# Tanh in place of Silu, and another order for the last two feed-forwards, in a fused attention and mixture-of-experts kernel

**Profile.** The page is one execution under the profiler, slowest core; times in us unless marked ns, Lnnn a source line. Parts: engine busy times, 40 slices in busy tenths (PEclk is TensorE's granted clock), DMA queues, the critical chain, the costliest instruction groups (busy, mean ns, idle before and its releaser), DMA issues. The chain is left out here.

```text
span 735.2 us, 11855 instructions
## 1 busy us (share of the span) xinstructions
PE 553.4 (75%) x4251; PEld 321.8 (44%) x4251; DVE 469.7 (64%) x1072; ACT 324.2 (44%) x486; POOL 267.0 (36%) x330
## 2 busy tenths in 40 slices
PE   2499999876887767562675876597886888776987
PEld 1277778754566656340231232234332343222544
DVE  2488485575657757579776878356875756871342
ACT  1023663514426566210253545154653548767432
POOL 3003767875400000436472345623553240020523
PEclk9799999976979989875596589589895899999989
DMA  9960511343346768344153104611035200102100
GB/s 265 305 177 29 183 59 54 98 114 128 99 79 141 200 148 215 102 72 70 36 115 66 32 25 87 135 17 46 4 64 108 30 17 31 34 5 37 29 29 29
DMA packets 92796, 64.60 MB, mean 88 GB/s; under 512 B 44081, under 2 KB 86723, under 8 KB 91779
## 3 DMA queue, kind: packets, MB, share of 16 engines
q1 hardware_dynamic: 87827, 54.78, 30.8%
q0 software_dynamic: 4096, 8.69, 4.4%
q10 hardware_dynamic: 816, 0.39, 0.5%
HBM read 31.00 MB, written 20.19 MB: 70 GB/s over the span
## 5 line engine op out<-in xcount | busy, mean ns | idle before, releaser
L1899 DVE TENSOR_REDUCE M<-ps 128x2 f32<-128x512 f32 x256 | 163.7, 683 | 59.1 <-PE ps L1141 58.3
L1080 ACT ACTIVATE RW<-ps 128x1024 f32<-128x1024 f32 x128 | 128.2, 1026 | 148.8 <-PE ps L1141 148.6
L1141 PE MATMUL ps<-RS 128*128 128x128 f16 (+3 forms) x912 | 91.9, 259 | 27.4 <-issue 13.5
L1141 PEld LDWEIGHTS ps<-RS 128*128 128x128 f16 (+1 forms) x912 | 78.2, 125 | 41.4 <-issue 24.4
L1141 PE MATMUL ps<-RW,Vs 128*32 128x256 f32 x1024 | 81.5, 444 | 9.0 <-ACT wqkvo L1100 7.3
L1141 PE MATMUL ps<-RS,RW 48*128 48x256 bf16 (+1 forms) x448 | 57.9, 309 | 23.6 <-DVE M L1899 16.0
L916 POOL DMA_INDIRECT RW<-expert_scratch,pos x32 | 31.0, 970 | 113.1 <-DMA expert_scratch<-RS 104.0
L958 POOL TENSOR_TENSOR RS<-RS,RW 128x512 f16<-128x512 f32 x32 | 36.7, 1157 | 61.2 <-ACT RW L1126 61.2
L1141 PE MATMUL ps<-tmp,xrow 48*128 48x256 bf16 x256 | 31.1, 327 | 31.8 <-DVE M L1899 25.6
L1141 PEld LDWEIGHTS ps<-RS,RW 48*128 48x128 bf16 (+1 forms) x448 | 30.6, 104 | 51.4 <-DVE M L1899 23.2
L1141 PE MATMUL ps<-RW,RS 50*128 50x512 bf16 (+1 forms) x224 | 42.0, 364 | 8.3 <-DVE RS L1736 2.5
(11 more groups left out here) (244 smaller groups left out, 970.1 us busy)
## 6 DMA issues: line engine op xcount, KB each, us to landing
expert_scratch<-RS SPq DMA_DIRECT2D x24, 256.0 KB, 2.9
RW<-in_wg SPq DMA_DIRECT2D x6, 384.0 KB, 6.3
RW<-in_wu SPq DMA_DIRECT2D x6, 384.0 KB, 6.0
RW<-in_w SPq DMA_DIRECT2D x3, 768.0 KB, 7.3
q_scratch<-RS SPq DMA_DIRECT2D x12, 192.0 KB, 2.4
acc<-in_x SPq DMA_DIRECT2D x4, 512.0 KB, 7.5
RS<-in_ctxT SPq DMA_DIRECT2D x8, 256.0 KB, 4.7
RS<-in_ctx SPq DMA_DIRECT2D x4, 512.0 KB, 5.4
```

The lines of the kernel that those rows point to most:

```text
L1080: act.activation(PT[:, k, :, :].rearrange("p i k -> p (i k)"), tile("st", n, 2), ACT.Exp, scale=float(HD) ** -0.5)\
L1141: return pe.matmul(out, lhsT, rhs, start=first, stop=last)
L1899: dve.tensor_reduce(M[:, 2 * p + kv // 2, at:at + 2], tile("smax", 2 * n + i).rearrange("p (a b) -> p a b", a=2), AX.X, ALU.max).then_inc( ...
```

**Old kernel.**

| | before |
|---|---|
| median of 3 runs | 743.77 us (738.08 to 744.44) |
| the profiled execution's own time | 736.97 us |
| its span in the profile | 735.2 us |
| busy share of the span: TensorE, VectorE, ScalarE, GpSimd | 75%, 64%, 44%, 36% |
| mean granted TensorE clock | 0.863 |
| feed-forward on ScalarE: 32 Silu (688 ns), 3 table loads for them | first at 482.1 us |

**Computes.**

```python
x = x + L0_xattn(layernorm(x), ctx)
x = x + L0_ffn(layernorm(x))        # 16 routed experts, 2 chosen for each row, 2 shared ones
x = x + L1_xattn(layernorm(x), ctx) # 16 heads of size 8, 4 key/value heads, sequence of 256
x = x + L1_ffn(layernorm(x))

def L1_ffn(x, W_up, W_gate, W_down):   # 256 -> 1024 -> 256
    wu, wg, wd = ternary_quant(W_up), ternary_quant(W_gate), ternary_quant(W_down)
    # ternary_quant(w): scale = mean(|w|) + 1e-8; clip(round(w / scale), -1, 1) * scale
    up   = einsum('bsd,ed->bse', x, wu)
    gate = einsum('bsd,ed->bse', x, wg)
    return einsum('bse,de->bsd', silu(up) * gate, wd)
```

**Change tried.** Silu(up) = up/2 x (1 + tanh(up/2)): ScalarE now takes the tanh, and VectorE adds one and multiplies by up4 from PSUM in an operation of its own ahead of the one with gate4; the constants follow, and the constant 0.25 takes the place of a per-partition scale. The third group's transposes and its first four slices are put among the last attention tiles (flush), in the PSUM banks that the maxima have left. The last group's feed-forward is done in two runs of two batches (256 columns each), the first without waiting for the other pair's output projection and layer norm, which are placed after its fifth slice; each has its own down4 and store. The low half on GpSimd is placed with the product instead of with the matmuls. The same tanh form is used for all four groups.

```diff
+RUNS = [(g, 0, GB) for g in range(NG - 1)] + [(NG - 1, 0, 2), (NG - 1, 2, 2)]
+
+
+def run_of(m):
+
+    return m // 2 if m < 2 * (NG - 1) else m - (NG - 1)
+
+
+def columns(r):
+
+    return slice(RUNS[r][1] * P, (RUNS[r][1] + RUNS[r][2]) * P)
...
+def flush(s, n):
+
+    e = EB * (NG - 2)
+    return {(STEPS, 0): [("xt4", NG - 2)], (STEPS, 1): [("ffn", e)], (STEPS, 2): [("ffn", e + 1), ("prod", e)],
+            (STEPS, 3): [("ffn", e + 2), ("prod", e + 1)], (STEPS + 1, 1): [("ffn", e + 3), ("prod", e + 2)]}.get((s, n), [])
...
+            p += flush(s, n)
+    g, r = NG - 1, NG - 2
+    e = EB * r
+    p += [("pv", 2 * STEPS - 2), ("pv", 2 * STEPS - 1), ("take", STEPS - 1)]
+    p += [("ffn", e + 4), ("prod", e + 3), ("ffn", e + 5), ("prod", e + 4), ("o1", 2 * g), ("o1s", 2 * g), ("inv", 2 * g + 1)]
+    p += [("ffn", e + 6), ("prod", e + 5), ("rows4", r + 1), ("ffn", e + 7), ("prod", e + 6), ("prod", e + 7), ("nd", 2 * g + 1)]
+    p += [("down4", 2 * g - 2), ("xt4", r + 1), ("down4", 2 * g - 1), ("down4s", r)]
+    for r in (r + 1, r + 2):
+        e = EB * r
+        if r == len(RUNS) - 1:
+            p += [("xt4", r)]
+        p += [("ffn", e)]
+        for n in range(e + 1, e + EB):
+            p += [("ffn", n), ("prod", n - 1)]
+            if r < len(RUNS) - 1 and n == e + 4:
+                p += [("o1", 2 * g + 1), ("o1s", 2 * g + 1), ("rows4", r + 1)]
+        p += [("prod", e + EB - 1), ("down4", r + g), ("down4s", r)]
...
+def feed_ring(r):
+
+    return "st" if r < NG - 2 else "max" if r == NG - 2 else "main"
...
+        return [("xt4", m, feed_ring(n), 1, 1) for m in two]
     if what == "ffn":
-        return [("up4", n, "st", 1, 1), ("gate4", n, "st", 1, 1)]
+        return [(m, n, feed_ring(n // EB), 1, 1) for m in ("up4", "gate4")]
     if what == "down4":
-        return [("down4", n, "st", 1, 2)]
+        return [("down4", n, "st" if run_of(n) < NG - 1 else "main", 1, 2)]
...
-            def down4(g):
-                sp.wait_ge(*empty("down4", 2 * g + 1))
-                sp.dma_start(a["out"][GB * g:GB * g + GB].rearrange("b s d -> s b d"), acc[:, GB * g:GB * g + GB, :]).then_inc(stored, 16)
+            def down4(r):
+                g, j, count = RUNS[r]
+                t = GB * g + j
+                sp.wait_ge(*empty("down4", (t + count) // 2 - 1))
+                sp.dma_start(a["out"][t:t + count].rearrange("b s d -> s b d"), acc[:, t:t + count, :]).then_inc(stored, 16)
...
-                e = n % EB
+                r, e = divmod(n, EB)
+                cols = columns(r)
                 pool.wait_ge(h_hi, n + 1)
-                if e == 0 and n:
-                    pool.wait_ge(*full("down4", 2 * (n // EB) - 1))
-                pool.tensor_tensor(hlo[:, e, :], h_sb[:, e % 2, :], hhi[:, e, :], ALU.subtract).then_inc(h_lo, 1)
+                if e == 0 and 0 < r < NG:
+                    pool.wait_ge(*full("down4", 2 * r - 1))
+                pool.tensor_tensor(hlo[:, e, cols], h_sb[:, e % 2, cols], hhi[:, e, cols], ALU.subtract).then_inc(h_lo, 1)
...
-                    act.wait_ge(ffn_consts, 7)
+                    act.wait_ge(ffn_consts, 4)
                 if n >= 2:
                     act.wait_ge(*empty("gate4", n - 2))
-                act.activation(s_sb[:, e % 2, :], tile("up4", n), ACT.Silu, scale=ffn_c[:, 0:1]).then_inc(emptied["up4"], 1)
+                act.activation(s_sb[:, e % 2, cols], tile("up4", n)[:, cols], ACT.Tanh, scale=ffn_c[:, 0:1]).then_inc(bent, 1)
...
-                act.activation(hhi[:, e, :], h_sb[:, e % 2, :], ACT.Copy).then_inc(h_hi, 1)
+                if e == 0 and 0 < r < NG:
+                    act.wait_ge(*full("down4", 2 * r - 1))
+                act.activation(hhi[:, e, cols], h_sb[:, e % 2, cols], ACT.Copy).then_inc(h_hi, 1)
...
-                        pe.wait_ge(*empty("xt4", 2 * g + 1))
+                        pe.wait_ge(*empty("xt4", 2 * r + 1))
                         if n == 0:
-                            pe.wait_ge(ffn_consts, 7)
+                            pe.wait_ge(ffn_consts, 4)
                     for m, x in enumerate((xhi, xlo)):
                         for d in range(DB):
-                            i = mm(tile(stage, n), tern[k][:, d * DE + e * P:d * DE + (e + 1) * P], x[:, d, :],
+                            i = mm(tile(stage, n)[:, cols], tern[k][:, d * DE + e * P:d * DE + (e + 1) * P], x[:, d, cols],
                                    m == 0 and d == 0, m == 1 and d == 1)
...
-                step(1, dve.tensor_scalar(ffn_c[:, 0:1], wscale[:, 0:1], -1.0, None, ALU.mult))
-                step(2, dve.reciprocal(ffn_c[:, 2:3], ffn_c[:, 0:1]))
-                step(3, dve.tensor_scalar(ffn_c[:, 1:2], ffn_c[:, 2:3], 0.5, None, ALU.mult))
-                step(4, dve.tensor_tensor(ffn_c[:, 2:3], wscale[:, 1:2], wscale[:, 2:3], ALU.mult))
-                step(5, dve.tensor_tensor(ffn_c[:, 3:4], ffn_c[:, 0:1], ffn_c[:, 2:3], ALU.mult))
-                step(6, dve.tensor_scalar(ffn_c[:, 2:3], ffn_c[:, 3:4], 2.0, None, ALU.mult))
+                step(1, dve.tensor_scalar(ffn_c[:, 0:1], wscale[:, 0:1], -0.5, None, ALU.mult))
+                step(2, dve.tensor_tensor(ffn_c[:, 1:2], wscale[:, 1:2], wscale[:, 2:3], ALU.mult))
+                step(3, dve.tensor_tensor(ffn_c[:, 2:3], ffn_c[:, 0:1], ffn_c[:, 1:2], ALU.mult))
                 dve.wait_ge(tern_done, 3 * QUARTERS)
-                dve.tensor_copy(ffn_c[:, 3:4], ffn_c[:, 2:3]).then_inc(ffn_consts, 1)
+                dve.tensor_scalar(ffn_c[:, 3:4], ffn_c[:, 2:3], 4.0, None, ALU.mult).then_inc(ffn_consts, 1)
...
+                dve.wait_ge(bent, n + 1)
+                dve.scalar_tensor_tensor(out=s_sb[:, e % 2, cols], in0=s_sb[:, e % 2, cols], scalar=1.0, in1=tile("up4", n)[:, cols],
+                                         op0=ALU.add, op1=ALU.mult).then_inc(emptied["up4"], 1)
                 dve.wait_ge(*full("gate4", n))
                 dve.wait_ge(*empty("up4", n))
                 if n >= 2:
                     dve.wait_ge(h_lo, n - 1)
                     dve.wait_ge(h_hi, n - 1)
-                dve.scalar_tensor_tensor(out=h_sb[:, e % 2, :], in0=tile("gate4", n), scalar=ffn_c[:, 1:2], in1=s_sb[:, e % 2, :],
+                dve.scalar_tensor_tensor(out=h_sb[:, e % 2, cols], in0=tile("gate4", n)[:, cols], scalar=0.25, in1=s_sb[:, e % 2, cols],
                                          op0=ALU.mult, op1=ALU.mult).then_inc(emptied["gate4"], 1)
...
-                for n in (2 * g, 2 * g + 1):
+            def down4(r):
+                g, first, count = RUNS[r]
+                for n in range((GB * g + first) // 2, (GB * g + first + count) // 2):
```

More of the change, by code:

```diff
@@ L329, in tiles_of @@
     if what == "xt4":
-        return [("xt4", m, "st", 1, 1) for m in two]
+        return [("xt4", m, feed_ring(n), 1, 1) for m in two]
     if what == "ffn":
-        return [("up4", n, "st", 1, 1), ("gate4", n, "st", 1, 1)]
+        return [(m, n, feed_ring(n // EB), 1, 1) for m in ("up4", "gate4")]
     if what == "down4":
-        return [("down4", n, "st", 1, 2)]
+        return [("down4", n, "st" if run_of(n) < NG - 1 else "main", 1, 2)]
     return []
@@ L349, in __init__ @@
                 at[ring] += size
-                counter = self.counter[stage] = "tiles" if ring == "main" else "late" if stage[-1] == "5" else stage
+                counter = self.counter.setdefault(stage, "tiles" if ring == "main" else "late" if stage[-1] == "5" else stage)
                 filled[counter] = filled.get(counter, 0) + 1
@@ L546, in build @@
         den_inv, inv_stored, normed = sem("den_inv"), sem("inv_stored"), sem("normed")
-        x_hi, h_hi, h_lo = sem("x_hi"), sem("h_hi"), sem("h_lo")
+        x_hi, bent, h_hi, h_lo = sem("x_hi"), sem("bent"), sem("h_hi"), sem("h_lo")
         stored = sem("stored")
@@ L815, in _ @@
                     does[what](*n)
-            sp.wait_ge(stored, 16 * NG)
+            sp.wait_ge(stored, 16 * len(RUNS))
         @block.gpsimd
@@ L947, in q1, with rows4 @@
                     split_queries(pool, n)
-            def rows4(g):
-                normalise(3, g)
+            def rows4(r):
+                g, j, count = RUNS[r]
+                run = slice(GB * g + j, GB * g + j + count)
+                pool.wait_ge(ln_mv[1], NG + r + 1)
+                pool.tensor_scalar(var[1][:, run], mv[1][:, run, 1], LN_EPS, None, ALU.add).then_inc(ln_rstd[1], 1)
+                pool.wait_ge(ln_rstd[1], 2 * (NG + r + 1) - 1)
+                pool.tensor_tensor(rstd[1][:, run], var[1][:, run], minus_half[:, 0:count], ALU.pow).then_inc(ln_rstd[1], 1)
             def ffn(n):
-                e = n % EB
+                r, e = divmod(n, EB)
+                cols = columns(r)
                 pool.wait_ge(h_hi, n + 1)
-                if e == 0 and n:
-                    pool.wait_ge(*full("down4", 2 * (n // EB) - 1))
-                pool.tensor_tensor(hlo[:, e, :], h_sb[:, e % 2, :], hhi[:, e, :], ALU.subtract).then_inc(h_lo, 1)
```

(81 more changed lines are left out.)

**Predicted.** ScalarE was taken to bound the drain and TensorE the kernel from 677 us on. A gain of 7.7 us at the end less 3.5 us lost in the pauses gave about 4 us: 743.8 to 739.5 us, range 731 to 747.

**Effect.** Change in run time: +2.5%.

The changed kernel took 758.63 us (median of 4 runs, 754.23 to 760.92) against 741.95 us (738.08 to 744.44, 4 runs) for the kernel before on the same chip: ratio 1.0248, 95% interval 1.0200 to 1.0296. It is slower by about 2.5%; 739.5 us and 4 us of gain had been forecast. All ratios here are worked out over the fast runs of a kernel alone (in a second, slower state a run takes some per cent longer), so they differ a little from the quotients of the medians. The profiled execution took 756.41 us, with a span of 754.7 us.

A forecast was written before the change was run, and what follows sets the result against it.

The forecast's parts named there:

- VectorE's idle time absorbs two thirds of the added operations in the pauses: Two mid-attention pauses: 12 us added over 16 slices, some two thirds absorbed; loss 3.5 us, net of table loads.
- the overlap with the drain of the attention: Attention drain: 6.9 and 2.8 us taken off the end, 6 us of ScalarE work added; net 3.7 us gained.
- the early start of the first half of the last group: Before the last group: removes TensorE's 2.1 us idle and the slow matmuls after it; about 4 us gained.
- smaller tiles in the last chain: Last chain, 4.2 us from last matmul to the end: shortens as its tiles halve, about 2 us gained.
- two VectorE operations a slice: Slices of 256 columns at the end: 0.45 us per operation against 0.88 us of TensorE; 2 us lost.
- The way to a slower kernel that was named: Pauses: additions exposed in full (12 us), maxima delayed, drain no shorter; about 748 us; slower by over 1% 0.08.

**Why the prediction was wrong.**

The forecast was 4 us faster; the kernel became 2.5% slower (ratio of its time to the time of the kernel before 1.0248, interval 1.0200 to 1.0296). Two causes make up that loss, and taking both away, with all else of the change left in, brought it back to 0.9973 (0.9935 to 1.0011).

The main cause is the tanh form in the two pauses of the attention, where the first two groups' feed-forwards run. It adds a VectorE operation of 0.68 us to each of 16 slices, 10.8 us, and it makes that operation, instead of ScalarE's, free the PSUM bank that TensorE needs for a later slice. The stretch of the kernel that holds both pauses grew from 186.0 to 197.3 us. With only the tanh form put into the old kernel it took 195.9 us and the kernel 1.0169 of its time (1.0087 to 1.0251); with the changed kernel put back to Silu in the pauses alone it took 187.6 us, and the ratio fell from 1.0248 to 1.0107.

The second cause is the order of work in the tail. The layer norm of the last batches was put among the products of the slices, each engine goes through its pieces in a fixed order, and VectorE idled 3.82 us at that layer norm for a result of GpSimd, which GpSimd in its turn computed only behind the low half of a slice; TensorE waited 3.17 us behind VectorE, and 1.29 us at the second such place. After each stop TensorE ran for microseconds at a granted clock of about 0.50. With VectorE's part of that layer norm moved behind the products and GpSimd's part ahead of the low half, and nothing else changed, the tail behind the last attention tile took 51.3 us instead of 60.5, on the same matmuls, with the mean granted clock at 0.99 instead of 0.88. Another execution of the unmoved tail took 58.5 us, so 7 to 9 us is the size of it. Which of the two moves mattered was not separated. By itself this edit lowered the ratio only from 1.0248 to 1.0212; with Silu put back in the pauses as well it lowered it from 1.0107 to 0.9973, and why it did so little alone stays open.

Point by point:

- Forecast: VectorE's idle time absorbs two thirds of the added operations in the pauses, and 3.5 us are lost. This step failed, and it is the largest. 10.8 us were added and 9.9 to 11.3 us lost, so in sum nothing was absorbed. The trace of before showed VectorE busy for only 60 to 70% of the pauses, but its idle time ended on TensorE's matmuls, and part of TensorE's on VectorE's product (one wait of 1.51 us in the first pause). Each waited for the other in turn, so the idle time was hardly a reserve. When the added operation was cut from 678 to 161 ns, its place and waits kept, 8.3 us of VectorE's time went and 5.7 of the 9.9 us came back. So VectorE's time is the larger part. The rest, about 4 us in one execution, is not settled: the short operations still take 2.6 us, a bank freed later may cost something too, and 1.7 us of it lies between the pauses, where no slice runs.
- Forecast: the overlap with the drain of the attention wins 3.7 us net, 6.9 and 2.8 us taken off and 6 added. This step held. The drain grew by 6.9 us (16.9 to 23.8), and with the two causes removed the kernel with the overlap needed 76.7 us for drain and tail and the one without it 81.1, a gain of 4.4 us.
- Forecast: the early start of the first half of the last group takes away TensorE's wait for normalised rows and the slow clock behind it, 4 us. This step failed. That wait is gone, but others took its place, and the worst of them (3.17 us) came from putting the rows' layer norm where products queue behind it. I looked only at whether the rows would be ready in time, not at what stands behind them in VectorE's order. Even with that mended, TensorE waits 2.8 us for a bank, behind the sum, the statistics and the reciprocal on VectorE, 1.3 us for the second half's transposes, and 3.6 us for ScalarE's hidden values at three hand-overs instead of two.
- Forecast: smaller tiles in the last chain win 2 us, and 2 us are lost to two VectorE operations a slice. Neither was tested by itself, but the traces bear on both. From the start of the last group of eight matmuls to the end of the span it is 4.6 us in the changed kernel and 5.3 in the one before, a gain of 0.7 us. The added operation takes 0.42 us for 256 columns (0.45 was estimated), and with the layer norm moved the last half's slices follow each other every 0.87 us without a wait of TensorE. Of all the halving and the early start together, without the overlap and with the layer norm moved, nothing is left: 81.1 us for drain and tail against 77.3 in the kernel before.
- The way to a slower kernel that was named (the additions exposed in full, up to 12 us, for 748 us) was the right one for the pauses. Its other half, that the drain would be no shorter because exponentials wait behind the feed-forward, did not come about; the stop in the tail, worth another 7 to 9 us, was in no term of the sum.

**What to carry to other kernels.**

Before idle time of an engine is counted as a reserve, look at what ends it: where two engines end each other's idle time, an operation added to either can cost its whole duration, though the engine is only 60 to 70% busy (here 10.8 us added, 9.9 to 11.3 us lost). An operation that waits for another engine should not be placed ahead of work that frees a buffer for a third; put the waiting operation behind the last such piece and its producer as early as it can stand. A form that spares table loads but costs the engine that others wait for should be weighed place by place: here it cost about 10 us in the first two groups, and whether it pays in the last two was not measured by itself.

**What the runs showed of the hardware.**

The clock adds to the price of a stop of TensorE. With two waits of 4.5 us in all removed and 1.2 us of others added, the tail of the kernel became shorter by 9.2 us: the same 304 matmuls were busy for 39.39 instead of 45.16 us, at a mean granted clock of 0.99 instead of 0.88. Against another execution with the stops in place (43.12 us busy at 0.93) the tail became shorter by 7.2 us. So, besides the waiting, 3.7 to 5.8 us went to matmuls at the lower clock, and how much differs from one execution to the next.
